# Attention and quantised FFN, one core: order planned with slack, half the stack transfers, moments in thirds, normalisations by GpSimd, two masks by TensorE

## Chip, core and metric

The kernel runs on one core of a Trainium2 chip. The metric is the device time of one execution in microseconds, the median of several runs. One more execution was profiled; the rows below come from it.

## What is computed

The reference is one post-norm transformer layer over x of shape (4, 2048, 256), in float32:

```python
q, k, v = heads(x @ Wq.T + bq), heads(x @ Wk.T + bk), heads(x @ Wv.T + bv)   # 16 heads of 16
att = softmax(where(tril, (q @ k.T) / sqrt(256), -inf))
x = layernorm(x + (att @ v) @ Wo.T + bo)
x_scale = max(amax(|x|, -1), 1e-6) / 127
x_q = clip(round(x / x_scale), -128, 127).astype(int8)
x = layernorm(x + (x_q @ weight_q.T) * x_scale * weight_scale + bias)
```

layernorm has no gain or bias and an epsilon of 1e-5.

## The kernel before

**Units.** The 8192 tokens are 16 blocks of 512 (n for projections, m for the work after attention). The 16 heads of each of the 4 batches form 4 groups of 4 heads, so there are 16 groups g. A group has 40 steps: for each chunk c of 512 queries (4 chunks), one step per tile of 128 keys that the causal mask leaves. Chunk c takes 4(c+1) steps, so 4, 8, 12 and 16.

**Three bf16 parts.** Queries and keys are split into three bf16 parts each, and six of the nine products are stacked along the contraction (`TERMS`): 96 rows of `q_stack` and `k_stack`, plus three rows that subtract the row maximum. `load_stacks` (L563) fetches them per group and chunk from DRAM with 12 transfers of 16 rows, all from SyncE's queue.

**Search, then steps.** Before the steps of chunk c of group g, a search must give the row maxima: 16(c+1) score tiles by TensorE (`sc` in `fill`, L837), each reduced by VectorE (`take_max`, L1015). A tile off the diagonal is a plain reduce (L1021); one on the diagonal first adds `causal` in a custom instruction that is followed by an accumulator read (L1024). Then `collect_max`, `split_max` on GpSimd, a transpose by TensorE, `copy_max_rows`, and two transfers (`rows_out`, `rows_in`) put the maxima into rows 96 to 98 of `q_stack`. The search of group g runs beside the steps of group g - 1 and ends 18 steps into g (`LATE`); for group 0 there are no steps to run beside.

**A step.** Four score tiles (`scores`, L881, three PSUM banks), four exponentials by ScalarE (`exp`, L946), on the diagonal a mask by GpSimd (`mask`, L686), and the product with the values (`times_v`, L892), which waits for that mask.

**Other work.** The projection of a block (`plan_projection`, L205) has eight pieces: two transposes of x, four of q and k, two of v; `evict_qk` (L1046, VectorE), `part0`, `rest`, `part1`, `part2` make the parts, on ScalarE and GpSimd. The blocks of batch b + 1 are planned from step 1 of group 4b on, a piece each 3.7 steps (L296 to L298). The final of a block (`plan_final`, L246) loads the denominators and the attention output, inverts, multiplies on GpSimd (`mult`, L718, which waits for two transfers), applies Wo, and does statistics (VectorE), the small arithmetic of the moments (`moments`, GpSimd, L726: 14 instructions in one piece), normalisation (`normalise`, ScalarE, L981), quantisation (`scaled`, `cap`), the FFN product, and the second layernorm. Block m's final starts 8 steps into the last group of its batch and 30 steps later for each following block; the last batch's finals are packed into group 15.

**Order.** Every engine runs a fixed list. `Plan.run` (L119) makes the lists by a simulation on the host: an engine takes the ready task with the lowest place; TensorE may not take a task whose place is more than 2 steps (`WINDOW`) above the lowest place among all its heads, ready or not. On the chip each engine executes its list in order and waits at a task whose input is late, with all that follows behind it. SyncE's issues are planned at 70 ns each.

## Time and profile before

| what | us |
|---|---|
| median of 3 runs (1883.40 to 1886.86) | 1885.59 |
| profiled execution | 1889.7 |
| its span, first to last instruction | 1887.9 |
| TensorE busy / VectorE busy / ScalarE busy / GpSimd busy | 1774.8 / 1601.9 / 1398.3 / 637.3 |
| first exponential of group 0 | 63.5 |
| first exponential of chunk 2 of group 0 | 134.1 |
| first exponential of chunk 3 of group 0 | 170.4 |
| first exponential of group 1 | 213.6 |
| last exponential of group 15 | 1823.5 |

Read it as three stretches: a start up to about 213, in which group 0 has its search alone, 15 groups of about 92 to 116 us, and an end of 64 us with the finals of the last blocks alone. TensorE's busy share counts matmuls whose ends are modelled, so a stretch that shows it full may still hold short pauses.

### The profile page before, as it was taken

Reading aid. Unit: us, or ns where it says so; the run is one execution under the profiler, and the core shown is the slowest. Engines: PE = TensorE matmul, PEld = TensorE weight load, DVE = VectorE, ACT = ScalarE, POOL = GpSimd, SP = SyncE. Lnnn points to the kernel's source line nnn. Section 1 sums busy time; section 2 is a strip of 40 time slices with the busy share of each in tenths; the row PEclk is TensorE's granted clock in tenths of the full one; section 3 lists DMA queues with packets and bytes.
Section 4 is the critical chain, followed back from the end, with each engine's and each line's share of the span. In section 5 each row is a group of like instructions: output and inputs, shape, how many; then the busy total and the mean of one; then the engine's idle time right before and its main releaser. Section 6 shows DMA issues by size and latency. Waiting matters only on the chain. (4 is left out here: it accounts for less than half of the span.)

```text
span 1887.9 us, 72246 instructions
## 1 busy us (share of the span) xinstructions
PE 1774.8 (94%) x29972; PEld 862.4 (46%) x29972; DVE 1601.9 (85%) x4124; ACT 1398.3 (74%) x2997; POOL 637.3 (34%) x1237
## 2 busy tenths in 40 slices
PE   7899999999899999999989999999989999999961
PEld 3334445555344444445444444445534454445421
DVE  4799888889899898889889898989989999999532
ACT  4347877777778788777777787877778777888861
POOL 5412213122335343331334262522232333311454
PEclk9989999999999999999999999999999999999975
DMA  7661413333243342415143351513233251401120
GB/s 228 184 138 63 132 57 89 98 90 101 62 111 113 86 137 70 148 59 122 40 105 101 106 153 41 131 68 98 84 87 86 62 114 39 130 15 38 44 86 29
DMA packets 168310, 176.72 MB, mean 94 GB/s; under 512 B 26992, under 2 KB 135024, under 8 KB 167984
## 3 DMA queue, kind: packets, MB, share of 16 engines
q1 hardware_dynamic: 166888, 171.42, 32.1%
q8 instruction: 237, 3.88, 0.9%
q14 instruction: 89, 0.73, 0.1%
q10 hardware_dynamic: 1096, 0.69, 0.1%
HBM read 103.61 MB, written 68.42 MB: 91 GB/s over the span
## 5 line engine op out<-in xcount | busy, mean ns | idle before, releaser
L950 ACT ACTIVATE probs<-banks 128x512 f32<-128x512 f32 (+3 forms) x2560 | 1194.6, 543 | 345.0 <-PE banks L796 338.2
L1021 DVE TENSOR_REDUCE max_part<-banks 128x1 f32<-128x512 f32 x1536 | 1001.6, 683 | 70.0 <-PE banks L796 64.2
L796 PE MATMUL banks<-q_stack,k_stack 99*32 99x512 bf16 (+3 forms) x10240 | 883.1, 350 | 12.2 <-ACT probs L950 7.0
L796 PE MATMUL banks<-k_stack,q_stack 96*32 96x512 bf16 (+3 forms) x10240 | 880.2, 352 | 9.8 <-DVE max_part L1021 3.6
L904 PE MATMUL banks<-probs,v_group 128*32 128x512 f32 (+3 forms) x5120 | 591.9, 532 | 26.8 <-POOL probs L690 26.1
L1024 DVE CUSTOM_DVE_ANT_0 masked_tile<-banks,causal 128x128 f32<-128x128 f32 (+3 forms) x1024 | 480.8, 483 | 44.3 <-PE banks L796 39.1
L796 PEld LDWEIGHTS banks<-q_stack,k_stack 99*32 99x32 bf16 x10240 | 298.7, 96 | 386.5 <-ACT probs L950 196.3
L796 PEld LDWEIGHTS banks<-k_stack,q_stack 96*32 96x32 bf16 x10240 | 301.7, 97 | 346.1 <-issue 131.9
L690 POOL TENSOR_SCALAR_AFFINE_SELECT probs<-probs 128x512 f32<-128x512 f32 x256 | 162.9, 638 | 723.3 <-ACT probs L950 692.4
L904 PEld LDWEIGHTS banks<-probs,v_group 128*32 128x32 f32 x5120 | 157.3, 110 | 107.8 <-POOL probs L690 38.8
L796 PE MATMUL banks<-xT,wT 128*32 128x512 f32 x1024 | 135.3, 618 | 0.4 <-ACT xT L962 0.4
L678 POOL TENSOR_TENSOR rest<-rest,parts 128x512 f32<-128x512 f32 x56 | 65.1, 1163 | 128.1 <-ACT parts L969 128.1
L683 POOL TENSOR_TENSOR parts<-rest,parts 128x512 bf16<-128x512 f32 x64 | 74.7, 1169 | 75.4 <-ACT parts L973 75.4
L796 PE MATMUL banks<-wT,xT 128*32 128x256 f32 x1152 | 74.6, 384 | 11.1 <-issue 11.1
L1024 DVE DVE_READ_ACCUMULATOR2_ANT max_part<- 128x1 f32 x1024 | 84.3, 82 | 0.0
L1050 DVE TENSOR_SCALAR rest<-banks,bqk 128x512 f32<-128x512 f32 x64 | 47.9, 749 | 39.2 <-PE banks L796 33.0
L985 ACT ACTIVATE z<-z,moment 128x256 f32<-128x256 f32 x112 | 64.4, 603 | 22.4 <-POOL moment L757 22.2
L969 ACT ACTIVATE parts<-rest 128x512 bf16<-128x512 f32 x64 | 40.5, 633 | 39.9 <-DVE rest L1050 39.4
L796 PE MATMUL banks<-wT,yT 128*32 128x256 f32 x896 | 58.5, 379 | 0.8 <-issue 0.5
L796 PEld LDWEIGHTS banks<-wT,xT 128*32 128x32 f32 x1152 | 40.6, 111 | 35.9 <-issue 18.8
L723 POOL TENSOR_TENSOR yT<-yT,inv 128x512 f32<-128x512 f32 x28 | 35.6, 1281 | 52.6 <-DMA yT<-y_scratch 26.3
L973 ACT ACTIVATE parts<-rest 128x512 bf16<-128x512 f32 x64 | 41.6, 650 | 14.4 <-POOL rest L678 7.6
(90 smaller groups left out, 829.8 us busy)
## 6 DMA issues: line engine op xcount, KB each, us to landing
q_stack<-q_parts SPq DMA_DIRECT2D x384, 64.0 KB, 3.0
k_stack<-k_parts SPq DMA_DIRECT2D x384, 64.0 KB, 3.1
v_scratch<-v_pad SPq DMA_DIRECT2D x32, 512.0 KB, 3.6
v_group<-v_scratch SPq DMA_DIRECT2D x64, 256.0 KB, 4.5
y_scratch<-o_sb SPq DMA_DIRECT2D x64, 256.0 KB, 4.3
q_parts<-parts SPq DMA_DIRECT2D x32, 384.0 KB, 3.0
k_parts<-parts SPq DMA_DIRECT2D x32, 384.0 KB, 3.5
x_in<-in_L_attn_x SPq DMA_DIRECT2D x18, 512.0 KB, 4.7
```

The source lines that it names most:

```text
L678: nc.gpsimd.tensor_tensor(out=rest[:, slot(u)], in0=rest[:, slot(u)], in1=parts[:, u, 0, :], op=ALU.subtract).then_inc(rest_ready, 1)
L683: nc.gpsimd.tensor_tensor(out=parts[:, u, 2, :], in0=rest[:, slot(u)], in1=parts[:, u, 1, :], op=ALU.subtract).then_inc(part2_ready, 1)
L690: nc.gpsimd.affine_select(out=tile, in_=tile, compare_op=ALU.is_ge, fill=0.0, base=0, pattern=[[0, HG], [1, P]], channel_multiplier=-1).th ...
L796: last = nc.tensor.matmul(out[lo:hi], left[:, lo:hi], right, **flags)
L904: last = nc.tensor.matmul(o_ps[h * VW:(h + 1) * VW, off:CH], v_group[g % 2][:, j, h, :], probs[:, s % PSLOTS, h, 0:w], start=(s in FIRST), ...
L950: nc.scalar.activation(probs[:, s % PSLOTS, h, 0:w], st_ps[t % PS_RING][:, 0:w], ACT.Exp, scale=SCALE).then_inc(exps_done, 1)
L969: nc.scalar.activation(parts[:, u, 0, :], rest[:, slot(u)], ACT.Copy).then_inc(part0_ready, 1)
L973: nc.scalar.activation(parts[:, u, 1, :], rest[:, slot(u)], ACT.Copy).then_inc(part1_ready, 1)
L985: nc.scalar.activation(z[s][:, t, :], z[s][:, t, :], ACT.Identity, bias=moment[:, which, 7, t:t + 1], scale=moment[:, which, 4, t:t + 1]). ...
L1021: last = nc.vector.reduce_max(slot, ps, AX_X)
L1024: last = nc.vector.tensor_tensor_reduce(out=masked_tile[:, BANK["sc", g, t], 0:keys], in0=ps[:, 0:keys], in1=causal[:, CH - keys:], scale= ...
L1050: nc.vector.tensor_scalar(rest[:, slot(u)], ring("qk", n, u), bqk[:, u:u + 1], None, ALU.add).then_inc(ring_taken[BANK["qk", n, u]], 1)
```

## The change

- **Order.** In `Plan.run` a task whose place is from 0 to 609 is planned as if its inputs came later by a number of ns that depends on its kind (`SLACK`); the 2-step window counts from the lowest place among the score, value and search tasks (`STEADY`) where there are such; after a task that is not in `URGENT`, an engine prefers one that is. SyncE's issues are planned at 430 ns each, counted per transfer. The projections of batches 1 to 3 start at step 14 instead of 1, a piece each 4.15 steps instead of 3.7.
- **Stacks.** The parts are kept in DRAM as (group, chunk, part, dimension, head, token), so that `load_stacks` needs 6 transfers (`RUNS`: three, two and one terms, the query part read repeatedly) instead of 12; `store_parts` needs two instead of one. For that the rows of Wq and Wk are permuted when they are copied, and the biases are loaded by 8 small transfers instead of 2.
- **Moments.** The 14 instructions are three tasks.
- **Normalisations.** Both move from ScalarE to GpSimd, as one tensor_scalar each (128 x 256).
- **Search mask.** In groups 0 and 1 (`ADDED_MASK`) TensorE adds the mask to a diagonal tile by one more product (`ident16` with `causal16`, 128 columns), and VectorE uses the plain reduce on the needed keys.
- **Evictions.** `evict_qk` of blocks 2 to 5 goes from VectorE to ScalarE.
- **Small.** The first score tile is planned after the copies of Wo and the FFN weight; TensorE starts after four constants instead of two.

```diff
+RUNS = [(0, 3), (3, 2), (5, 1)]
...
+STEADY = ("st", "pv", "sc")
+URGENT = STEADY + ("exp", "evict_out", "take", "collect", "copy_rows", "mask", "split")
...
+SLACK = dict(mult=6000, recip=5000, xb=5000, add_z=1500, z=2500, xn=3000, amax=2000, inv=1500, scaled=2500, cap=2000,
+             rT=2000, copy_rT=1000, ffn=1500, scale_ffn=1000, z2=1500, out=3000, xnb=2000, mom1=1500, mom2=1500,
+             scale=1500, xT=3000, copy_xT=600, qk=600, v=600, evict_qk=600, part0=600, rest=600, part1=600, part2=600,
+             evict_v=600, rows=800, split=300, load_y=0)
+RELAXED = (0, NSTEP * (GROUPS - 1) + 10)
...
+        return bool(lax.get(engine)) and head[3][0] not in URGENT, head[0]
...
-                lowest = min(h[0] for h in heads)
+                lowest = min([h[0] for h in heads if h[3][0] in STEADY] or [h[0] for h in heads])
...
+                    if RELAXED[0] <= place < RELAXED[1]:
+                        ready += SLACK.get(task[0], 0)
...
-    PLAN.add("sp", place, 70, dma_ns, task, needs)
+    PLAN.add("sp", place, ISSUE_NS * issues, dma_ns, task, needs)
...
+ACT_EVICTS = (2, 3, 4, 5)
...
-            on_act(a["xn"] + 0.5 * t, C, ("xn", m, t), [("mom1", m)], None, 2)
+            on_pool(a["xn"] + 0.1 * t, 400, ("xn", m, t), [("mom1", m, 2)])
...
-            on_act(a["out"] + 0.5 * t, C, ("out", m, t), [("mom2", m)], None, 2)
+            on_pool(a["out"] + 0.1 * t, 400, ("out", m, t), [("mom2", m, 2)])
...
-    on_pool(a["mom1"], 3600, ("mom1", m), [("bn1", m, t) for t in range(TPC)])
+    for part in range(3):
+        on_pool(a["mom1"], (1150, 2200, 1100)[part], ("mom1", m, part), [("bn1", m, t) for t in range(TPC)] + (
+            [("mom1", m, part - 1)] if part else []))
...
-    plan_projection(n, [NSTEP * G * b + 1 + (8 * j + k) * 3.7 for k in range(8)])
+    plan_projection(n, [NSTEP * G * b + 14 + (8 * j + k) * 4.15 for k in range(8)])
...
+ADDED_MASK = (0, 1)
...
-        on_sp(place, 3900, ("stacks", g, c), needs)
+        on_sp(place, 2900, ("stacks", g, c), needs, 2 * len(RUNS))
...
-                for term, pair in enumerate(TERMS):
-                    for stack, scratch, part in zip((q_stack, k_stack), qk_parts, pair):
-                        rows = scratch[g * HG * HD:(g + 1) * HG * HD, c, part].rearrange("(h d) t -> d h t", d=HD)
-                        sp.dma_start(stack[term * HD:(term + 1) * HD, g % 2, c], rows
-                                     ).then_inc(stack_loaded[g % 2][c], 16)
+                for first, terms in RUNS:
+                    rows = slice(first * HD, (first + terms) * HD)
+                    q_rows = qk_parts[0][g, c, TERMS[first][0]].unsqueeze(0).broadcast_to([terms, HD, HG, CH])
+                    sp.dma_start(q_stack[rows, g % 2, c], q_rows).then_inc(stack_loaded[g % 2][c], 16)
+                    sp.dma_start(k_stack[rows, g % 2, c], qk_parts[1][g, c, 0:terms].rearrange("s d h t -> (s d) h t")
+                                 ).then_inc(stack_loaded[g % 2][c], 16)
...
+            def normalise(m, t, which, done):
+                s, turn = set_of(m)
+                if t == 0:
+                    pool.wait_ge(affine_ready[which], m + 1)
+                nc.gpsimd.tensor_scalar(z[s][:, t, :], z[s][:, t, :], moment[:, which, 4, t:t + 1],
+                                        moment[:, which, 7, t:t + 1], ALU.mult, ALU.add).then_inc(done, 1)
...
+                    added = kc == c and a in ADDED_MASK
                     last = product(ps[:, 0:cols], q_stack[:KS, a % 2, c, h, i * P:(i + 1) * P],
-                                   k_stack[:KS, a % 2, kc, h, 0:cols], start=True, stop=True)
+                                   k_stack[:KS, a % 2, kc, h, 0:cols], start=True, stop=not added)
+                    if added:
+                        last = product(ps[:, i * P:cols], ident16[:], causal16[:], start=False, stop=True)
...
-                if kc < c:
-                    last = nc.vector.reduce_max(slot, ps, AX_X)
+                if kc < c or g in ADDED_MASK:
+                    last = nc.vector.reduce_max(slot, ps if kc < c else ps[:, 0:keys], AX_X)
```

## Rows read from the trace of the kernel before

**Rows 1.** page: span, then busy us, share, instructions by engine

```profile
span 1887.9 us, 72246 instructions
...
PE 1774.8 (94%) x29972; PEld 862.4 (46%) x29972; DVE 1601.9 (85%) x4124; ACT 1398.3 (74%) x2997; POOL 637.3 (34%) x1237
```

**Rows 2.** windows by stage: busy per engine (instructions), granted clock, DMA share, GB/s

```profile
0.00:63.00 63.00, 53.13 (x555) 24.62 (x559) 28.85 (x66) 22.65 (x37) 31.85 (x35) 0.97 0.76 238
...
63.00:213.00 150.00, 142.42 (x2150) 60.76 (x2142) 135.06 (x353) 87.02 (x184) 32.85 (x53) 0.92 0.40 105
...
213.00:320.00 107.00, 107.00 (x1796) 52.51 (x1796) 94.06 (x242) 83.60 (x181) 28.09 (x45) 1.00 0.31 94
...
426.00:533.00 107.00, 100.65 (x1748) 48.17 (x1743) 95.17 (x255) 81.61 (x178) 33.36 (x72) 0.97 0.32 84
...
1629.00:1721.00 92.00, 90.89 (x1604) 45.15 (x1600) 88.45 (x238) 76.19 (x168) 22.54 (x50) 1.00 0.20 58
...
1721.00:1824.00 103.00, 93.61 (x1552) 43.13 (x1544) 60.08 (x135) 85.64 (x186) 46.67 (x97) 0.97 0.19 61
...
1824.00:1888.00 64.00, 11.27 (x200) 6.94 (x200) 16.02 (x31) 16.93 (x31) 30.40 (x73) 0.57 0.15 47
```

**Rows 3.** who waited for whom, TensorE: us in total, times, longest us

```profile
PE banks L904 <- POOL probs L690: 26.1, 24, 4.5
```

**Rows 4.** timeline of GpSimd: start us, us, instruction [idle before, releaser]

```profile
511.41 1.26 POOL L723 TENSOR_TENSOR yT<-yT,inv 128x512 f32<-128x512 f32 x1 [8.50 <-DMA yT<-y_scratch]
```

**Rows 5.** timeline of TensorE: the first and the last of three waits

```profile
513.32 1.51 PE L904 MATMUL banks<-probs,v_group 128*32 128x384 f32 x8 [4.09 <-POOL probs L690]
...
1402.28 1.51 PE L904 MATMUL banks<-probs,v_group 128*32 128x384 f32 x8 [4.50 <-POOL probs L690]
```

**Rows 6.** windows, the ten microseconds around the first of them

```profile
510.00:520.00 10.00, 6.68 (x68) 2.58 (x72) 3.49 (x9) 3.58 (x8) 7.76 (x18) 0.66 0.20 49
```

**Rows 7.** timeline of TensorE, group 0: two sets of score tiles

```profile
109.67 0.35 PE L796 MATMUL banks<-q_stack,k_stack 99*32 99x128 bf16 x8
...
133.58 0.45 PE L796 MATMUL banks<-q_stack,k_stack 99*32 99x128 bf16 x8
```

**Rows 8.** groups of VectorE's instructions, 63 to 155: busy us, mean ns, idle before

```profile
L1021 DVE TENSOR_REDUCE max_part<-banks 128x1 f32<-128x512 f32 x96 | 61.9, 683 | 2.3 <-PE banks L796 2.2
...
L1050 DVE TENSOR_SCALAR rest<-banks,bqk 128x512 f32<-128x512 f32 x6 | 4.5, 751 | 5.3 <-PE banks L796 2.9 <-POOL parts L683 2.2
```

**Rows 9.** timelines, group 0: chunk 2's maxima collected, sent for; chunk 3's collected

```profile
114.76 0.19 DVE L1035 TENSOR_REDUCE neg_max<-max_part 128x16 f32<-128x48 f32 x1
...
121.34 0.24 ACTq L529 DMA_DIRECT2D q_stack<-max_scratch  x1
...
155.41 0.22 DVE L1035 TENSOR_REDUCE neg_max<-max_part 128x16 f32<-128x64 f32 x1
```

**Rows 10.** timeline of SyncE's queue: the last of the twelve transfers of one stack

```profile
36.64 0.43 SPq L572 DMA_DIRECT2D k_stack<-k_parts  x1
```

**Rows 11.** timeline of VectorE: the first eviction of a projection

```profile
17.18 0.75 DVE L1050 TENSOR_SCALAR rest<-banks,bqk 128x512 f32<-128x512 f32 x1 [6.36 <-PE banks L796]
```

**Rows 12.** groups of GpSimd's instructions by form: one input, and two inputs

```profile
L690 POOL TENSOR_SCALAR_AFFINE_SELECT probs<-probs 128x512 f32<-128x512 f32 x256 | 162.9, 638 | 723.3 <-ACT probs L950 692.4 <-PE banks L796 26.5 <-PE banks L809 4.0
...
L777 POOL TENSOR_TENSOR z<-yT,xb 128x512 f32<-128x512 f32 x28 | 35.7, 1278 | 32.2 <-DVE yT L1085 32.1
```

**Rows 13.** timeline of ScalarE: one block's four normalisations

```profile
1771.53 2.08 ACT L985 ACTIVATE z<-z,moment 128x256 f32<-128x256 f32 x4 [0.42 <-POOL moment L757]
```

**Rows 14.** timeline of VectorE: the accumulator read and the next reduce

```profile
76.47 0.08 DVE L1024 DVE_READ_ACCUMULATOR2_ANT max_part<- 128x1 f32 x1
...
76.47 0.68 DVE L1021 TENSOR_REDUCE max_part<-banks 128x1 f32<-128x512 f32 x1
```

**Rows 15.** timeline of VectorE: the cap alone, and beside GpSimd's addition

```profile
1781.43 0.68 DVE L1119 TENSOR_SCALAR r<-inv 128x1024 bf16<-128x1024 f32 x1
...
1833.45 1.77 DVE L1119 TENSOR_SCALAR r<-inv 128x1024 bf16<-128x1024 f32 x1 [1.93 <-ACT inv L993]
```

More of the change, by code:

```diff
@@ L145, in run @@
                     if ready <= now:
-                        if best is None or place < best[0]:
+                        if best is None or self.key(head, engine, lax) < self.key(best, engine, lax):
                             best = head
@@ L154, in run @@
                 place, busy, result, task, needs, opens, frees = best
+                lax[engine] = task[0] not in URGENT
                 kinds[task[0]].pop()
@@ L198, in on_pool, with on_sp @@
     PLAN.add("pool", place, ns, ns + 60, task, needs, None, frees)
-def on_sp(place, dma_ns, task, needs=()):
-    PLAN.add("sp", place, 70, dma_ns, task, needs)
+def on_sp(place, dma_ns, task, needs=(), issues=1):
+    PLAN.add("sp", place, ISSUE_NS * issues, dma_ns, task, needs)
+ACT_EVICTS = (2, 3, 4, 5)
 def plan_projection(n, places):
@@ L316 @@
         needs = [("stacks", g, c)] if t == 0 or MAXT[t - 1][0] != c else []
-        on_pe(places[t], cols * 0.4167 + 3, ("sc", g, t), needs, ("sc", g, t))
-        on_dve(places[t], cols * 1.043 + 65, ("take", g, t), [("sc", g, t)], ("sc", g, t))
+        diagonal = kc == c
+        on_pe(places[t], cols * 0.4167 + 3 + 56 * (diagonal and g in ADDED_MASK), ("sc", g, t), needs, ("sc", g, t))
+        on_dve(places[t], cols * 1.043 + (150 if diagonal and g not in ADDED_MASK else 65), ("take", g, t),
+               [("sc", g, t)], ("sc", g, t))
         if t in MAX_END:
@@ L724, in mult, with moments @@
                                         ).then_inc(yT_ready, 1)
-            def moments(m, which):
+            def moments(m, which, part):
                 turn, chain = 10 * m, moment_chain[which]
@@ L729, in moments @@
                 diff, both, mean, var, rstd, square, rate, shift = (moment[:, which, f] for f in range(8))
-                pool.wait_ge(stats_ready[which], TPC * (m + 1))
-                nc.gpsimd.tensor_tensor(out=diff, in0=mean_e, in1=mean_o, op=ALU.subtract)
-                nc.gpsimd.tensor_tensor(out=both, in0=m2_e, in1=m2_o, op=ALU.add)
-                nc.gpsimd.tensor_tensor(out=mean, in0=mean_e, in1=mean_o, op=ALU.add).then_inc(chain, 1)
-                pool.wait_ge(chain, turn + 1)
@@ L963, in copy_xT, with evict_qk @@
                                      ).then_inc(ring_taken[BANK["xT", n, i]], 1)
+            def evict_qk(n, u):
+                if n == ACT_EVICTS[0] and u == UNITS[0]:
+                    act.wait_ge(biases_loaded, 16 * (2 * G + 4))
+                    act.nop(nofuse=True)
+                wait_filled(act, "qk", n, u)
+                if count(n, u) > 2:
+                    act.nop(nofuse=True)
+                    act.wait_ge(part2_ready, count(n, u) - 2)
+                nc.scalar.activation(rest[:, slot(u)], ring("qk", n, u), ACT.Identity, bias=bqk[:, u:u + 1]
+                                     ).then_inc(ring_taken[BANK["qk", n, u]], 1)
             def part0(n, u):
```

137 lines of the change are left out of this document (82 added, 55 removed).

## The prediction

> **What bounds the kernel now.** I read the page first, then a table of windows, one for each stage, then the waits of TensorE, then the timelines where a wait or a pause stands. The page shows TensorE busy for 1774.8 of 1887.9 us and VectorE for 1601.9 [rows 1]; two engines near full mean that an average tells little, and the stages must be taken apart. The windows show three kinds of stage [rows 2].
>
> In the first, up to 213 us, group 0 is searched and computed. From 63 to 213, 150 us go by for one group; an ordinary one such as group 1 takes 107, and group 14, without projections or finals, 92. VectorE is busy for 135 of the 150, and TensorE's granted clock is 0.92: TensorE has pauses there and VectorE sets the pace. The second kind is the middle, where TensorE is full and VectorE at 88 to 96%. Group 3 is the odd one: no projections, little of finals, yet 107 us, with TensorE idle for 6 and a clock of 0.97. The third is the last group (103 us, ScalarE busy 85.6) and the end of 64 us, which is one block's chain of small steps at a clock of 0.57.
>
> Who waited for whom shows what the middle loses: TensorE waited 26.1 us, in 24 waits, for GpSimd's mask [rows 3]. The timeline of GpSimd shows why in group 3: it stood for 8.50 us at the multiplication of a final, whose input was still in a DMA, and the mask that TensorE needed was queued behind it [rows 4]. TensorE then stood for 4.09 us; the same wait comes back in groups 7 and 11, three in all, the last of 4.50 us [rows 5]. In the ten microseconds around the first the granted clock is 0.66, part of the time the lower level (1.2 of 2.4 GHz) after the standstill, which takes (1 - 0.66) x 10 = 3.4 us more of work [rows 6].
>
> In group 0 the order shows as a pause. Two sets of score tiles of chunk 1's last step ran at 109.67; the remaining two came at 133.58, 24 us later, after transposes and a query product of block 4 that the list put ahead of them [rows 7]. Chunk 2 cannot start before. Meanwhile VectorE ran the search of chunk 3, with six evictions of projections among it, 4.5 us [rows 8]. Chunk 2's maxima were collected at 114.76 and sent for at 121.34, chunk 3's were collected at 155.41 [rows 9].
>
> **The change part by part.** The sum is made against the profiled span of 1887.9 us. That execution took 1889.7, which is 4.1 above the median of 1885.6 (0.2%, about what a measurement of this kernel can tell from no change), so I subtract the sum from the median.
>
> (a) *Slack and true issue times.* Multiplications are planned 6 us later than their inputs, and SyncE's issues at 430 ns instead of 70 (the row has 0.43 us for one [rows 10]). Of the 8.50 us at which GpSimd stood, 6 go, and the wait of 4.09 with them. Three waits of 4.1 to 4.5, 13 us together, and their clock, 3 x 3.4 = 10: 23 us. What is late next there is the mask itself, behind its exponentials, which TensorE does not wait for in an ordinary group. Bounds: 0, where the block only moves, to -23. I take **-23**.
>
> (b) *Group 0.* The window now counts from the score and search tasks, and projections start at step 14, so nothing of block 4 stands ahead of chunk 1's last step. Chunk 2 can start when its maxima land, about 3 us after 121.34, 10 us before its 134.1. Chunk 3's search loses the 4.5 us of evictions (ScalarE takes those of blocks 2 to 5; it is busy 87 of 150 us there [rows 2]), so it is collected at 151 instead of 155.41, and its maxima need 9 to 10 us from there, as chunk 2's did from 114.76: 160. Chunk 2's own 36 us from 124 end at 160 too, against 170.4. That is 10 us; what is late next is VectorE, on both. I take **-8**; bounds 0 (another task takes the place) to -20 (VectorE stands idle for 34 of the first 63 us, and an earlier search of chunk 1 would use half of that).
>
> (c) *Half the transfers.* Six fewer issues of 0.43 us are 2.6 us for each of 64 stacks. TensorE waits for no stack now, so by themselves they are worth nothing; the cover is the search that runs a group ahead, and without it the 2.6 us would count in group 0's four chunks. They help (a), by bringing loads of the finals forward on SyncE's queue. One more store per part costs 0.43 us of that queue. **0**; bounds -3 to +2.
>
> (d) *The start.* Six more bias transfers, 6 x 0.43 = 2.6 us on SyncE, come before VectorE's and now ScalarE's first use. The first eviction, at 17.18, came out of a wait of 6.36 for TensorE [rows 11], which covers 2.6 us unless the biases now land last. **0**, at worst +2.6.
>
> (e) *Moments in thirds.* The 26.1 us without the three long waits are 13 us in 21 waits. The moments are a block of about 4.2 us in which a mask may have to wait; the longest third is planned at 2.2. Half of the masks' wait, less what comes from other causes: **-4**, bounds 0 to -13.
>
> (f) *Normalisations by GpSimd.* 128 instructions of 128x256 with one input. The trace has none; the nearest rows are a one-input select of 128x512 (638 ns, so about 320 for half) and a two-input addition of 128x512 (1278, so 640) [rows 12]. Between 41 and 82 us of GpSimd; I take 0.40 us each, 51 us, nearer the one-input row. GpSimd is busy for 637 of 1888, so the engine has room; but each may hold a mask for its length. On ScalarE four of them take 2.08 us [rows 13], so no block's chain gets longer. Cost on the path **+2**, bounds 0 to +26 (the waits for masks double).
>
> (g) *ScalarE's relief.* 128 x 0.52 = 67 us leave it and 16 evictions come. It waits for TensorE in the middle, so that is worth nothing there. In the last group, where it is busy 85.6 of 103, twelve normalisations are 6 us: **-3**, bounds 0 to -6.
>
> (h) *Mask by TensorE.* 128 tiles get four matmuls of 128 columns. Group 14 ran 1604 matmuls in 92 us [rows 2], 57 ns each at a mean of 435 columns (an estimate that counts the float32 ones the same): four of 128 columns are 4 x 57 x 128/435 = 67 ns, 8.6 us in all. Eight such ended 0.35 us after the first began [rows 7], so four are at most 0.17, 22 us. VectorE saves almost nothing: the accumulator read starts with the next reduce, in the same 0.01 us [rows 14]. More than half of both searches runs while VectorE is the bound and TensorE has pauses; the rest falls into group 1, which is full: **+3**, bounds 0 to +22.
>
> (i) *Projections later and wider.* A batch's 32 pieces took 118 steps and now take 133, so 6 pieces go into the fourth group of a batch, which had none. A piece is about 1.4 us of TensorE (group 1 takes 107 - 92 = 15 us more than group 14 for 10.8 pieces). Batches 2 and 3: 6 pieces, 8 us, leave full groups and come to groups 7 and 11, where I take 3 of them as free: -3 each. Batch 1's leave group 0 where TensorE isn't the bound: +2. **-4**, bounds -10 to +6.
>
> Sum: -23 - 8 + 0 + 0 - 4 + 2 - 3 + 3 - 4 = -37, so 1885.6 - 37 = **1849 us**. The end of 64 us keeps its chain.
>
> **The rivals.**
>
> *The blocks only move* (0.17). The order is still fixed; GpSimd stands at another late input. For it: the wait was for a DMA, and 2.5 of 8.5 us remain even by the plan. Against: it recurs at one place of each batch and from one cause. Then (a) is 0: 1849 + 23 = 1872.
>
> *GpSimd becomes the clog; slower* (0.11). Each normalisation sits in the same list as the masks. If each holds a mask for which TensorE already waits, for 0.64 us, all 128 cost 82 us. It decides from 37 / 0.64 = 58 of 128 on. With 90 of them: 1849 + 58 = 1907. For it: 24 of 256 masks are late already. Against: GpSimd idles for two thirds, and the product that needs a mask is planned 2.4 steps, some 6 us, after its step.
>
> *GpSimd slows VectorE* (0.08). The cap of a block took 0.68 us alone and 1.77 beside an addition on GpSimd [rows 15]. With more on GpSimd, all 16 caps may run so: 16 x 1.09 = 17 us on an engine that is nearly full: 1849 + 17 = 1866. The Trainium skill (GPSIMD Engine Reference, Key points) says that GpSimd shares its SBUF interfaces with VectorE and that instructions of VectorE in a two-port mode, or with two SBUF inputs, contend; by that rule the reduces from PSUM would not suffer, and the trace agrees in so far as the caps are long only beside GpSimd.
>
> *The order gives more* (0.15). Group 0's search starts earlier too, and short pauses of the middle, which a busy TensorE hides, go: (b) at -20, (e) at -13, (i) at -10, (g) at -6: 1849 - 30 = 1819.
>
> *Nothing in sum* (0.06). The front's gain and the blocks' are eaten by (f) and (h) at about 13 and 22: 1885.
>
> **How the numbers follow.** The forecast has 0.43, 1838 to 1862. Faster by over 0.2%: forecast, moved blocks, slowed VectorE, more = 0.83; within 0.2%: 0.06; slower: 0.11. The range 1814 to 1880 takes in the forecast, the first and third rivals and most of the fourth, some 0.8; the worst bounds of (f) and (h) together lie beyond.
>
> **What would show it.** Right: no wait of TensorE over 2 us for a mask in groups 3, 7 and 11, and a clock of 1.00 there; chunk 1's last step of group 0 without a pause, group 1's first exponential at 203 to 207 instead of 213.6; normalisations on GpSimd at 0.3 to 0.64 us; stacks in six transfers. Wrong: the total of TensorE's waits for masks stays near 26 us or grows; GpSimd stands long at some DMA; group 1 takes over 110 us; groups 4 and 8, with fewer projection pieces, don't get shorter.

## The result, and the profile after

| | before | after |
|---|---|---|
| median, us | 1885.59 | 1873.14 (5 runs) |
| ratio to before, 95% interval | | 0.9932 [0.9915, 0.9950] |
| profiled execution / its span | 1889.7 / 1887.9 | 1871.8 / 1870.0 |
| first exponential of group 0 / chunk 2 of group 0 / group 1 | 63.5 / 134.1 / 213.6 | 64.0 / 132.4 / 210.9 |
| last exponential | 1823.5 | 1804.4 |

The change is faster by 0.7%, 12.5 us where 37 were forecast: the sign is right, the range holds it, the size is a third. One of the five runs after took 2031.11 us at a granted clock of 0.86; the ratio leaves it out.

The page of the kernel after, to set beside [rows 1]: TensorE's busy time has not changed, ScalarE and VectorE have less, GpSimd has more.

```profile
span 1870.0 us, 72704 instructions
...
PE 1774.4 (95%) x30484; PEld 851.4 (46%) x30484; DVE 1592.5 (85%) x3980; ACT 1346.9 (72%) x2885; POOL 711.1 (38%) x1367
```

Its windows by stage, beside [rows 2, 6]: busy us of PE, PEld, DVE, ACT and POOL (instructions), granted clock, DMA share, GB/s. The fourth is group 3, the fifth group 4.

```profile
0.00:64.00 64.00, 49.17 (x586) 23.74 (x590) 25.83 (x44) 24.95 (x41) 31.51 (x36) 0.95 0.80 221
64.00:211.00 147.00, 142.14 (x2510) 65.85 (x2506) 129.23 (x250) 90.28 (x191) 33.22 (x52) 0.94 0.37 104
211.00:316.00 105.00, 104.86 (x1856) 54.67 (x1850) 90.38 (x220) 83.18 (x180) 23.03 (x41) 1.00 0.32 92
419.00:524.00 105.00, 104.14 (x1828) 49.63 (x1820) 95.32 (x246) 82.15 (x177) 35.98 (x66) 1.00 0.35 96
...
525.00:642.00 117.00, 113.79 (x1948) 50.51 (x1944) 105.35 (x275) 82.52 (x180) 55.36 (x110) 1.00 0.36 98
...
1805.00:1870.00 65.00, 12.81 (x200) 7.52 (x200) 15.86 (x31) 6.79 (x11) 39.11 (x83) 0.53 0.14 46
```

Group 3 has lost its standstill (idle 0.9 of 105 us, clock 1.00 instead of 0.97), but is only 1.2 us shorter: it holds more matmuls, 1828 against 1748. Group 4 has grown. The waits of TensorE, beside [rows 3] (total us, times, longest):

```profile
PE banks L862 <- ACT probs L1022: 7.5, 19, 1.0
...
PE banks L973 <- POOL probs L744: 3.6, 4, 2.0
```

The groups of GpSimd by form, beside [rows 4, 12, 13] (busy us, mean ns, idle before): GpSimd stood 12.4 us ahead of the multiplications in the whole run, where before (last line) it was 52.6. A normalisation takes 562 ns there.

```profile
L820 POOL TENSOR_SCALAR z<-z,moment 128x256 f32<-128x256 f32 x112 | 61.4, 562 | 0.4
...
L777 POOL TENSOR_TENSOR yT<-yT,inv 128x512 f32<-128x512 f32 x28 | 35.5, 1279 | 12.4 <-DMA yT<-y_scratch 7.7 <-DMA inv<-inv_scratch 4.8
...
L723 POOL TENSOR_TENSOR yT<-yT,inv 128x512 f32<-128x512 f32 x28 | 35.6, 1281 | 52.6 <-DMA yT<-y_scratch 26.3 <-DMA inv<-inv_scratch 17.2 <-ACT probs L950 9.0
```

To see where time went I split each span at the groups' first exponentials, and each stretch into counted work of TensorE and standstill, which is the rest: pauses, and the time that a lower clock adds. The work is an estimate: every matmul's columns at 2.4 GHz, float32 ones twice, products that fill a quarter of the array's columns a quarter. In groups 1 and 2, where TensorE is full, this leaves 7.4 of before's 212.5 us as standstill, so the estimate is near. Length, and standstill behind the stroke, in us (the runs are described below):

```
                  before        after         e9            e13           e16           e18           e8
to group 1        213.6/50.5    210.9/46.6    218.8/55.7    209.3/50.8    214.9/51.7    212.3/53.9    212.8/48.5
groups 1, 2       212.5/ 7.4    207.9/ 7.4    211.9/ 6.9    208.2/ 8.7    212.0/ 7.0    207.2/ 7.7    207.8/ 7.4
groups 3, 7, 11   319.8/44.6    316.4/16.4    287.6/18.0    320.2/14.5    289.7/16.1    316.4/16.3    350.0/44.4
groups 4, 8       231.3/13.2    234.8/21.4    237.0/16.4    227.1/18.6    230.9/13.0    235.1/21.7    225.0/16.5
groups 5,6,9,10   443.8/22.1    434.2/24.4    449.2/26.3    435.9/25.0    448.8/25.9    434.3/24.6    447.3/36.1
groups 12 to 15   402.5/43.5    400.2/39.1    396.2/35.3    398.8/39.6    397.9/38.3    401.8/40.7    409.3/50.3
end                64.4/58.2     65.6/59.5     65.2/59.0     65.5/59.3     68.0/61.8     58.8/52.6     61.1/54.9
all              1887.9/239.5  1870.0/214.8  1866.0/217.6  1865.1/216.6  1862.2/213.8  1865.9/217.4  1913.3/258.0
```

Before to after, the standstill fell by 24.7 us and the work grew by 6.8, which are the 512 added matmuls of the mask (512 x 128 columns / 2.4 GHz / 4 = 6.8). Groups 3, 7 and 11 lost 28.2 us of standstill, but got 24.8 of work from other groups; groups 4 and 8 stand 8.2 longer.

### The profile page after: what moved, and what is told of

Its sections match the earlier page's. It is cut to its first block and busy times, and to the rows that moved or that the text cites. A ratio compares the mean times of both kernels' runs of the same rounds, so it can differ in the third digit from the quotient of the medians.

```text
span 1870.0 us, 72704 instructions
## 1 busy us (share of the span) xinstructions
PE 1774.4 (95%) x30484; PEld 851.4 (46%) x30484; DVE 1592.5 (85%) x3980; ACT 1346.9 (72%) x2885; POOL 711.1 (38%) x1367
## 5 line engine op out<-in xcount | busy, mean ns | idle before, releaser
L1096 DVE TENSOR_REDUCE max_part<-banks 128x1 f32<-128x512 f32 (+3 forms) x1664 | 1050.8, 667 | 95.8 <-PE banks L862 88.3
L862 PE MATMUL banks<-k_stack,q_stack 96*32 96x512 bf16 (+3 forms) x10240 | 863.2, 350 | 13.1 <-DVE max_part L1096 7.1
L862 PE MATMUL banks<-q_stack,k_stack 99*32 99x512 bf16 (+3 forms) x10240 | 847.0, 349 | 12.6 <-ACT probs L1022 7.5
L1099 DVE CUSTOM_DVE_ANT_0 masked_tile<-banks,causal 128x128 f32<-128x128 f32 (+3 forms) x896 | 422.4, 482 | 54.4 <-PE banks L862 50.8
L862 PEld LDWEIGHTS banks<-k_stack,q_stack 96*32 96x32 bf16 x10240 | 297.8, 96 | 371.2 <-issue 174.4
L862 PEld LDWEIGHTS banks<-q_stack,k_stack 99*32 99x32 bf16 x10240 | 293.9, 96 | 369.7 <-ACT probs L1022 199.6
L973 PEld LDWEIGHTS banks<-probs,v_group 128*32 128x32 f32 x5120 | 157.3, 110 | 76.1 <-issue 12.8
L732 POOL TENSOR_TENSOR rest<-rest,parts 128x512 f32<-128x512 f32 x56 | 65.2, 1165 | 77.8 <-ACT parts L1052 77.7
L1099 DVE DVE_READ_ACCUMULATOR2_ANT max_part<- 128x1 f32 x896 | 73.0, 81 | 0.0
L820 POOL TENSOR_SCALAR z<-z,moment 128x256 f32<-128x256 f32 x112 | 61.4, 562 | 0.4
L862 PEld LDWEIGHTS banks<-wT,xT 128*32 128x32 f32 x1152 | 40.2, 113 | 37.0 <-issue 18.1
L862 PEld LDWEIGHTS banks<-xT,wT 128*32 128x32 f32 x1024 | 32.9, 113 | 47.9 <-issue 36.4
L1178 DVE BATCH_NORM_STATS2 stats<-z 128x6 f32<-128x256 f32 x112 | 46.3, 418 | 1.2 <-POOL z L841 1.1
```

Of the source, the lines that this page charges most:

```text
L732: nc.gpsimd.tensor_tensor(out=rest[:, slot(u)], in0=rest[:, slot(u)], in1=parts[:, u, 0, :], op=ALU.subtract).then_inc(rest_ready, 1)
L820: nc.gpsimd.tensor_scalar(z[s][:, t, :], z[s][:, t, :], moment[:, which, 4, t:t + 1], moment[:, which, 7, t:t + 1], ALU.mult, ALU.add).the ...
L862: last = nc.tensor.matmul(out[lo:hi], left[:, lo:hi], right, **flags)
L973: last = nc.tensor.matmul(o_ps[h * VW:(h + 1) * VW, off:CH], v_group[g % 2][:, j, h, :], probs[:, s % PSLOTS, h, 0:w], start=(s in FIRST), ...
L1096: last = nc.vector.reduce_max(slot, ps if kc < c else ps[:, 0:keys], AX_X)
L1099: last = nc.vector.tensor_tensor_reduce(out=masked_tile[:, BANK["sc", g, t], 0:keys], in0=ps[:, 0:keys], in1=causal[:, CH - keys:], scale= ...
```

## The experiments

Ratios are to the kernel before on the same chip; the change has 0.9932. A ratio in us is 1885.6 times its distance from 1 (the change: -12.8). Each edit makes a new order of everything behind it: group 0's first exponential alone lies between 61.4 and 67.6 us in the kernels with six transfers per stack. So a difference of 2 or 3 us need not come from the part that was edited.

**The parts undone singly.** First the slack.

```diff
-RELAXED = (0, NSTEP * (GROUPS - 1) + 10)
+RELAXED = (0, 0)
```

> The changed kernel with no kind of task planned late (the span of places with slack is empty); all else as changed. Theory S (slack took away TensorE's long waits for a mask): the waits for masks rise from 3.6 us to 16 or more, groups 3, 7 and 11 go from 105.5 to about 113 us, and the time rises from 1873 by 15 to 25, to 1888 to 1898. Rival R1 (SyncE's true issue times, or the moments in thirds, did it): the waits for masks stay under 8 us and the time within 5 us of 1873.

1875.45 us, 0.9940 [0.9922, 0.9959]. Waits for the mask rise to 13.9 us in 10, none over 3.5; groups 3, 7 and 11 grow to 112.3 to 112.7, and 4 and 8 fall to 111.4 and 111.8. GpSimd stands at the multiplications again:

```profile
L777 POOL TENSOR_TENSOR yT<-yT,inv 128x512 f32<-128x512 f32 x28 | 35.5, 1279 | 45.8 <-DMA inv<-inv_scratch 26.8 <-DMA yT<-y_scratch 19.1
```

So in groups 3, 7 and 11 the slack does what (a) says: it takes away stands of 5.0 to 6.5 us at six multiplications, three waits of TensorE of 2.8 to 3.5 us, and 20.9 us of the three groups' length. But groups 4 and 8 are 11.6 longer with it, and in sum it is worth 1.5 us by the ratios (5.1 by the profiled spans), not 20. Theory S has the place but not the time, rival R1 the time but not the waits.

The added products of the mask:

```diff
-ADDED_MASK = (0, 1)
+ADDED_MASK = ()
```

> The changed kernel with the mask of all searches by VectorE again (no group gets it from TensorE). Theory S (TensorE paces even the first two groups, so that 128 more products of 128 columns cost their 6.8 us): 1866 to 1870. Rival R2 (VectorE paces the start and the plain reduce relieves it): 1873 to 1880, with group 1's first exponential later than 210.9 us.

1871.18, 0.9913 [0.9898, 0.9928]: -3.6 us against the change by the ratios, inside the intervals. Of the 6.8 us of work, half comes back.

The projections' places:

```diff
-[NSTEP * G * b + 14 + (8 * j + k) * 4.15 for k in range(8)]
+[NSTEP * G * b + 1 + (8 * j + k) * 3.7 for k in range(8)]
```

> The changed kernel with the projections of batches 1 to 3 planned from step 1 on, 3.7 steps apart, as before. Theory S (the projections' TensorE work moved into groups 3, 7 and 11 and used up what the vanished waits had freed; total work is conserved): groups 7 and 11 fall from 105.5 to about 97, groups 4 to 6 and 8 to 10 rise by 2 to 3 each, group 0 is not shorter; time 1870 to 1878. Rival R3 (the later start of the projections is itself the gain): 1880 or more, with group 0 above 150 us again.

1881.62, 0.9969 [0.9957, 0.9981], +7.0 us. Groups 3, 7 and 11 fall to 95, groups 5, 9 and 13 rise to 120.4, 120.5 and 111.3, and group 0 takes 152.2: rival R3, by both of its signs. Undone singly, this is the largest gain beside the planner's. What it is alone, e13 below shows.

Both normalisations back on ScalarE (`on_act` and `nc.scalar.activation` in place of `on_pool` and `nc.gpsimd.tensor_scalar`):

> The changed kernel with both normalisations on ScalarE again. Theory S (they are worth nothing where ScalarE waits for TensorE anyway, 3 to 5 us in group 15): 1873 to 1879. Rival R4 (GpSimd, now busy for 55 of the 117 us of groups 4 and 8, is what lengthened these): groups 4 and 8 fall from 117 to 114 or less and the time to 1862 to 1868.

1875.18, 0.9935 [0.9920, 0.9950]: no change in sum, out of two that cancel. Rival R4 fell, as groups 4 and 8 come down only to 115.9. The end falls to 58.2 us; groups 12 to 14 rise by 8.6, where TensorE's waits for ScalarE's exponentials grow (13.2 us in all instead of 7.5).

The window of the front:

```diff
-                window = FRONT_WINDOW if lowest < 0 else WINDOW
+                window = FRONT_WINDOW if lowest < 18 else WINDOW
```

> The changed kernel, but TensorE's queue keeps its wide window of the front until the lowest place of its steady work is 18 instead of 0. Theory W: in group 0 the narrow window, which comes on when the search for group 0 passes place 0, holds the steps of chunk 1 back (no exponential between 108.3 and 121.4 us in the changed kernel). Then the pause goes, chunk 2's first exponential comes near 122 instead of 132.4, group 1's first one 3 to 6 us before 210.9, and the time is 1867 to 1870. Theory V: VectorE's search for groups 0 and 1 sets the end of the front. Then chunks 1 and 2 start earlier all the same, but group 1's first exponential stays within 1 us of 210.9, and the time is 1872 to 1874.

1873.22, 0.9928 [0.9912, 0.9944]. The timelines of ScalarE's exponentials, first the change, then this run (start, us, idle before):

```profile
108.75 0.60 ACT L1022 ACTIVATE probs<-banks 128x512 f32<-128x512 f32 x1 [0.92 <-PE banks L862]
122.09 0.60 ACT L1022 ACTIVATE probs<-banks 128x512 f32<-128x512 f32 x1 [12.73 <-PE banks L862]
```

```profile
110.17 2.03 ACT L1022 ACTIVATE probs<-banks 128x512 f32<-128x512 f32 x4 [0.93 <-PE banks L862]
112.65 0.94 ACT L1022 ACTIVATE probs<-banks 128x256 f32<-128x256 f32 x3 [0.45 <-PE banks L862]
114.51 2.75 ACT L1022 ACTIVATE probs<-banks 128x512 f32<-128x512 f32 x7 [0.93 <-PE banks L862]
118.84 0.28 ACT L1022 ACTIVATE probs<-banks 128x128 f32<-128x128 f32 x1 [1.58 <-PE banks L862]
127.30 1.09 ACT L1022 ACTIVATE probs<-banks 128x512 f32<-128x512 f32 x2 [4.82 <-PE banks L862]
```

The pause of 13 us in chunk 1, in which TensorE ran tiles of chunk 3's search, is gone, so the window held it, and chunk 2 starts at 127.3 instead of 132.4. Group 1 starts at 213.0 instead of 210.9, with 1.6 of that from a later start of group 0. Chunk 3's search ends at 155.7 (149.6 in the change): what the steps won, the search lost. Steps of group 0 that run earlier bring nothing: theory V in time.

The last four blocks normalised by ScalarE, twelve by GpSimd (`if m < 12` in both places):

> The changed kernel with both normalisations of the last four blocks (12 to 15) on ScalarE, of the other twelve on GpSimd. Theory E: GpSimd's normalisations cost only behind the last exponential, where ScalarE is free and GpSimd has the moments and the products with the inverted denominators queued behind them. Then the end is 58 to 59 us instead of 65.6 (as with all on ScalarE), groups 12 to 14 keep 106.9, 99.4 and 97.1, and the time is 1865 to 1867. Rival D: the transfers of the last inverted denominators set the end, and its 58 us with all on ScalarE came from blocks finished earlier. Then the end is 64 us or more and the time 1871 to 1874.

1868.40, 0.9898 [0.9881, 0.9914]: 6.4 us better than the change, and the end is 58.9, as theory E has it. The timelines of GpSimd at the end show why, the change first, then this run, then the kernel before. The multiplication of block 15 is `xT<-xT`; `z<-yT,xb` are the two sums of block 14.

```profile
1821.86 2.49 POOL L841 TENSOR_TENSOR z<-yT,xb 128x512 f32<-128x512 f32 x2 [4.71 <-DVE yT L1160]
1825.22 0.20 POOL L786 TENSOR_TENSOR moment<-stats 128x4 f32<-128x4 f32 x1 [0.87 <-DVE stats L1178]
...
1828.48 2.48 POOL L777 TENSOR_TENSOR xT<-xT 128x512 f32<-128x512 f32 x2
```

```profile
1823.33 1.26 POOL L843 TENSOR_TENSOR z<-yT,xb 128x512 f32<-128x512 f32 x1 [5.59 <-DVE yT L1170]
1825.28 2.48 POOL L779 TENSOR_TENSOR xT<-xT 128x512 f32<-128x512 f32 x2 [0.69 <-DMA xT<-inv_scratch]
1827.72 1.27 POOL L843 TENSOR_TENSOR z<-yT,xb 128x512 f32<-128x512 f32 x1
```

```profile
1840.11 2.48 POOL L777 TENSOR_TENSOR z<-yT,xb 128x512 f32<-128x512 f32 x2 [5.44 <-DVE yT L1085]
...
1847.81 2.49 POOL L723 TENSOR_TENSOR xT<-xT 128x512 f32<-128x512 f32 x2
```

In the change the multiplication stands behind block 14's sums and most of its moments and starts 24.1 us after the last exponential; in e6 it lies between the sums and starts 18.2 after it. From its start to the end of the span it is 40.1 to 42.2 us in all 20 kernels of this study, so the end goes with its place in GpSimd's list. But GpSimd's normalisations didn't put it late: before, with all of them on ScalarE, it started 24.3 us after the last exponential too. It started 17.5 to 18.2 after it in the five kernels that have both thirds of the moments and the last normalisations on ScalarE (e4, e6, e12, e14, e18), and 21.0 to 26.7 after it in all others. So e6 shows a gain that the end had to give, not a loss that the change had made. A version that only moves the multiplication wasn't tried.

Twelve transfers per stack, one for each term and operand:

```diff
-RUNS = [(0, 3), (3, 2), (5, 1)]
+RUNS = [(t, 1) for t in range(6)]
```

> The changed kernel with twelve transfers per stack instead of six (each of one term, same bytes in all, same layout in the scratch). Theory P: the transfers' bytes, not their issues, pace the five stacks ahead of group 1, and later SyncE has time to spare; only the first stack's issues lie ahead of group 0. Then group 0's first exponential comes 2 to 4 us later, the rest stays, and the time is 1873 to 1877. Rival Q: SyncE's 24 issues per group hold up the finals' loads. Then GpSimd waits for its inputs again (over 15 us in all against 7.7 and 4.8), and the time is 1880 or more.

1875.02, 0.9934 [0.9918, 0.9951]: no change, as theory P has it. But group 0 started at 57.6 us instead of 64.0, against my expectation. In the DMA view of 48 to 60 us the row maxima (last column: us from issue to landing) pass sooner; the change first, then this run.

```profile
max_scratch<-max_rows ACTq DMA_DIRECT2D x1, 12.0 KB, 5.9
```

```profile
max_scratch<-max_rows ACTq DMA_DIRECT2D x1, 12.0 KB, 4.5
```

The moments in one piece:

```diff
-    for part in range(3):
-        on_pool(a["mom1"], (1150, 2200, 1100)[part], ("mom1", m, part), ...
+    on_pool(a["mom1"], 4450, ("mom1", m, 2), [("bn1", m, t) for t in range(TPC)])
```

> The changed kernel with each moment chain as one piece again (same instructions, 4450 ns planned for the piece). Theory H (term e of the prediction): a whole chain of some 5 us on GpSimd stands ahead of masks and splits, and thirds took 4 us off TensorE's waits. Then the time is 1876 to 1879, and the waits for the mask grow from 3.6 us to 8 or more. Rival N: with the planner knowing late inputs, a mask is never due right behind a chain, and the thirds bring nothing. Then 1872 to 1874, waits for the mask under 5 us.

1871.37, 0.9922 [0.9908, 0.9935]; waits for the mask 4.3 us in 2, one of 3.8. Rival N: the thirds bring nothing, as long as GpSimd normalises.

Evictions of blocks 2 to 5 back on VectorE (`ACT_EVICTS = ()`):

> The changed kernel with the four blocks 2 to 5 evicted from q and k by VectorE again instead of ScalarE. Theory V: VectorE's search sets the pace of groups 0 and 1, and 16 evictions of some 0.6 us more lie on it. Then group 1's first exponential comes 4 to 8 us later than 210.9, and the time is 1876 to 1880. Rival C: TensorE, with ScalarE's exponentials, sets the pace of group 0 once the search has its lead. Then group 1's first exponential moves by less than 2 us, and the time is 1872 to 1875.

1872.60, 0.9930 [0.9917, 0.9942]; group 1 starts at 213.0, 1.4 of the 2.1 us later with group 0. Rival C: they bring nothing.

**What the planner does.** All moves kept, and with them urgent first and the window, but no slack and 70 ns per issue.

```diff
-ISSUE_NS = 430
+ISSUE_NS = 70
...
+RELAXED = (0, 0)
```

> The changed kernel with no slack and with 70 ns planned for each issue of SyncE, so that the planner believes its inputs as it did before; all moves of work stay. Theory K: knowing that inputs are late, by either way, is what took the long waits for the mask away. Then TensorE again waits over 15 us for the mask in three long waits in groups 3, 7 and 11, and the time is 1880 to 1888. Rival L: the projections' later places took them away, as they spread the work of those groups. Then the waits for the mask stay near the 13.9 us in 10 without slack, none over 4 us, and the time is 1873 to 1877.

1909.45, 1.0118 [1.0099, 1.0137]: theory K, and slower than either expected. TensorE's waits, TensorE's timeline at the longest of them, and GpSimd's just before:

```profile
PE banks L973 <- POOL probs L744: 37.6, 16, 5.8
```

```profile
977.85 1.08 PE L973 MATMUL banks<-probs,v_group 128*32 128x256 f32 x8 [5.84 <-POOL probs L744]
```

```profile
968.11 1.28 POOL L777 TENSOR_TENSOR yT<-yT,inv 128x512 f32<-128x512 f32 x1 [7.63 <-DMA yT<-y_scratch]
```

It is the pattern of [rows 4, 5] again. Three more of the long waits (5.7, 5.1 and 3.9 us) stand behind an addition of a final, `xb<-xb,bo_all`, for whose x in a transfer GpSimd waits 7.10, 6.45 and 5.12 us. So the moves with the old issue times make the kernel 22 us slower, though urgent first and the window are in it, and issue times and slack together are worth 35. The issue times alone are worth 34: e1 differs from this run in them alone (0.9940 against 1.0118). How they do it in this order is open, as GpSimd's waits for the transfers of the finals fall only from 75.2 us to 64.5, while TensorE's for masks fall from 37.6 to 13.9.

Now the other way round: the kernel before, with the planner's edits alone: issue times with twelve per stack, slack, urgent first, and the window, which the prediction counted in (b).

> The kernel before with the planner's edits alone: the slack, 430 ns for each issue of SyncE (twelve per stack, as that kernel has), urgent work first, and the window against the steady work; no transfer, normalisation, mask or projection is moved. Theory A (term a of the prediction): the three long waits for the mask go, and with them 13 us of waits and up to 10 us of clock; groups 3, 7 and 11 come down by some 7 us each, and the time is 1860 to 1868. Theory M: the planner only pays with the moved work, and without it the late inputs' work is pushed into the next group, where TensorE then stops for ScalarE. Then groups 4 and 8 grow by what 3 and 7 lose, and the time is 1880 to 1892. If the two parts simply added up (the moves with the old planner +22 us, the whole -12.5), it would be 1851.

1866.24, 0.9890 [0.9877, 0.9904], -20.7 us: theory A, and better than the whole change. Its waits for the mask, and its windows of group 0 and group 3:

```profile
PE banks L922 <- POOL probs L708: 4.0, 6, 1.7
```

```profile
60.00:219.00 159.00, 151.42 (x2218) 66.41 (x2220) 137.08 (x356) 89.97 (x191) 35.68 (x55) 0.90 0.43 110
...
431.00:527.00 96.00, 95.01 (x1700) 46.42 (x1696) 90.60 (x242) 78.90 (x173) 22.07 (x52) 1.00 0.27 76
```

Groups 3, 7 and 11 come down by 32 us together (26.6 of standstill, the rest of work that other groups now do), and group 0 takes 8 more.

Without the slack (issue times, urgent first and window only):

> The kernel before with the planner's edits but for the slack: 430 ns for each issue of SyncE, urgent work first, the window against the steady work; nothing is moved. Theory I: knowing when SyncE's transfers really land is what takes the long waits for the mask away. Then groups 3, 7 and 11 are below 100 us, no wait for the mask is over 3 us, and the time is within 4 us of 1866. Rival S: the slack does it, and in the changed kernel it was only doubled by the later places. Then groups 3, 7 and 11 stay over 104 us, with waits for the mask of 4 us and more, and the time is 1876 to 1888.

1869.95, 0.9905 [0.9892, 0.9919], -17.9: theory I in time, though groups 3, 7 and 11 are at 100 and the waits for the mask at 7.9 us in 15, none over 1.7. GpSimd hardly stands at the multiplications any more:

```profile
L732 POOL TENSOR_TENSOR yT<-yT,inv 128x512 f32<-128x512 f32 x28 | 35.7, 1294 | 4.5 <-DMA inv<-inv_scratch 4.2
```

The slack adds less than 3 us, with overlapping intervals. Urgent first and the window weren't tried on this kernel without the issue times; in e8 they did not keep the long waits away.

**Single parts on top of the planner.** The later places alone:

> The planner's edits alone, as in e9, and beside them only the projections' later, wider places. Theory G: the later places are a gain of their own, as with the other moves (8.5 us): group 0 comes down from 158.5 to some 148 us, groups 3, 7 and 11 go up from 95.9 to some 105, groups 5, 6, 9 and 10 come down by 4 each, and the time is 1856 to 1862. Then the other moves lose 11 to 17 us against it. Rival F: the places only repair what the other moves break, and alone they shift work from group 0 and from groups 5 and 9 into 3, 7 and 11 without a sum. Then the time is 1864 to 1869, and the other moves lose some 7 us.

1867.00, 0.9888 [0.9873, 0.9904]: rival F. Group 1 starts 9.5 us earlier than in e9 (209.3 against 218.8), and groups 3, 7 and 11 take 32.6 us more, while groups 4 and 8 take 9.9 less and 5, 6, 9 and 10 take 13.3 less. So the work that leaves other groups comes back in a stretch where TensorE is full.

Both normalisations by GpSimd alone:

> The planner's edits alone, as in e9, and beside them only both normalisations of all blocks by GpSimd. Theory N: they lengthen the end by GpSimd's queue (from 65.2 us, where the end already waits for VectorE and GpSimd, by 0 to 2) and take GpSimd's time from the early projections in groups 5, 9 and 13 (116, 115.3 and 101.6 us with the planner alone, 120 and 111 in e3). Then the time is 1872 to 1878. Rival O: GpSimd has the room (34% busy with the planner alone), ScalarE wins 0.5 us of TensorE's waits per block, and the time is 1862 to 1867.

1864.19, 0.9882 [0.9868, 0.9895]: rival O, though the end is 2.8 us longer. TensorE's waits for exponentials fall from 7.3 to 3.2 us and for masks rise from 4.0 to 8.9.

The mask by TensorE alone:

> The planner's edits alone, as in e9, and beside them only the mask of the searches for groups 0 and 1 by TensorE's 128 added products. Theory T: TensorE sets the pace from group 0 on (its counted columns grow by 6.8 us), and VectorE's search, relieved by nothing that shows, gives little back. Then group 1's first exponential comes 2 to 6 us later than the planner's 218.9, and the time is 1868 to 1873. Rival U: VectorE's search sets the front, the products lie in its waits, and group 1's first exponential comes at 215 to 219; the time is 1863 to 1867.

1870.36, 0.9902 [0.9886, 0.9918], +2.3 us with overlapping intervals; group 1 starts at 217.6, not later. Neither theory has both of its signs.

**Two undone together.** Places and normalisations (e3 and e4):

> The changed kernel with two parts undone at once: the projections at their early places, as in e3, and both normalisations on ScalarE, as in e4. Theory J: GpSimd's normalisations take the time in which its masks and halvings of the early projections have to run, so that the early places are dear only with them. Then groups 5, 9 and 13 fall from 120.4, 120.5 and 111.3 us to some 116, 115 and 102 (as with the planner alone), and the time is 1866 to 1871, 10 to 15 below e3. Rival Z: the two are independent; the normalisations on ScalarE shorten the end by 7 us and lengthen group 13. Then 1880 to 1884.

1873.68, 0.9929 [0.9916, 0.9941], 7.5 us below e3, of which 6.0 in the end; group 5 falls to 117.5, but groups 9 and 13 stay at 120.7 and 109.9. The time lies between the ranges of J and Z, and the gain is at the end, where Z has it: J is not borne out.

Start and end:

> The changed kernel with the last four blocks normalised by ScalarE, and with group 0's stacks (still six transfers each) planned as twelve, so that the front has the order of the run with twelve transfers and the later groups that of the changed kernel. Theory O: the order of the front, not the number of transfers, gave that run its early start (group 0's first exponential at 57.6 us against 64.0) and group 1's at 205.2. Then group 0 starts at 57 to 59, group 1 at 204 to 207, the end is 58 to 59 us, and the time is 1860 to 1864. Rival X: the smaller transfers of that run let the row maxima through the queues sooner (4.5 us from issue to landing against 5.9), and with six the start falls back to 63 to 65. Then 1866 to 1869.

1866.28, 0.9892 [0.9877, 0.9908]. The end is 59.7 us; group 0 starts at 62.6, row maxima 5.7 us on their way. Near rival X: the same order with six transfers doesn't start as early as with twelve.

The mask's products and the end's normalisations undone:

> The changed kernel with the mask's products taken out again and the last four blocks normalised by ScalarE. If the two costs add up (2 us from e2, 5 from e6), the time is 1865 to 1868, the end 58 to 60 us, and the parts left (half the transfers, thirds, evictions, places, twelve blocks on GpSimd) bring nothing against the planner alone (1866). If those parts bring what the forecast gave them (some 10 us in all), it is below 1860. If the front loses again by another order what the mask's products cost, as in e2 (66.8 us to the first exponential against 64.0), it is 1868 to 1870.

1864.05, 0.9883 [0.9869, 0.9898], 9.2 us better than the change, as e2 and e6 add up to (3.6 + 6.4). With e16 it is the fastest measured; both beat both kernels. Against e9 it is the same (0.9890): half the transfers, thirds, evictions, later places and twelve blocks on GpSimd bring nothing in sum, though the end is 6.4 us shorter than e9's (58.8 against 65.2). So elsewhere they lose some 5 us. (Its profiled execution lies 3.5 us above its median.)

## Why the prediction was right in part and wrong in size

**The step that failed** is the sum beside (a): the moves of work were added to the planner's gain as gains of their own, -14 in all, and came to +8. Of the 24 us that are missing in the total, (b), (e) and (i), forecast at -16 and worth nothing by e10, e11 and e13, are the largest part.

**(a), -23: the size held, the reason half.** The planner's edits alone gave -20.7 [-23.2, -18.1] (e9). The three waits went, and the clock came back to 1.00 in group 3, as the prediction read it from [rows 3 to 6]. But the time doesn't hang on "6 of the 8.50 us go" by slack: without slack -17.9 are left (e15), and with slack undone in the change only 1.5 are lost (e1). The 430 ns carry most of it. In the order of before, with urgent first and the window beside them (e15), GpSimd stands 4.5 us at the multiplications instead of 52.6. In the changed order they alone are worth 34 us (e8 against e1), though it still stands 45.8 us there until the slack comes.

**(b), -8: wrong, the term that missed by most.** Group 1's first exponential was forecast at 203 to 207 and came at 210.9. Chunk 2 was to start at 124 us and started at 132.4. Block 4's transposes and products, which I named from [rows 7], had only 5.6 us of TensorE in those 24 us, and nearly all the rest went to the search's own tiles. In the change such tiles fill a pause of 13 us without block 4, and e5 shows that the window put them there. And an earlier group 1 isn't worth its difference: e13 starts it 9.5 us sooner than e9 with the same time, as the postponed projections are then done where TensorE is full. I counted the front's gain in full and the work that it postpones only in (i).

**(i), -4: 0** (e13). Its own test, shorter groups 4 and 8, failed against before: they grew from 115.4 and 115.9 to 117.2 and 117.6. On the planner alone they did get shorter, by 9.9 us together. But the 3 us that I took as free in each of groups 7 and 11 weren't there: groups 3, 7 and 11 took 32.6 us more and lost only 3.5 of standstill. The 7 us in e3 are repair: with the other moves made, early places cost more than they do alone; which of the moves makes it so e14 didn't settle.

**(e), -4: 0** (e10). The short waits for masks, from which I took half, had gone with the planner (4.0 us left in e9).

**(c), 0: right in sum** (e7, no difference, out of an earlier start and longer groups). **(d), 0:** group 0 starts 0.5 us later, with the other moves of the front in it; (d) wasn't tried by itself.

**(f) and (g), +2 and -3:** an instruction took 562 ns, not the 400 that I took near the one-input row; the bounds of 320 and 640 hold it. On the planner alone both terms together are -1.5 us (e16), near the forecast's -1. The end kept its chain nearly, as forecast: 65.6 us against 64.4. That 6.4 us could be had there by another place of block 15's multiplication (e6) isn't in the forecast.

**(h), +3: right**, 2.3 (e17) and 3.6 (e2). The work is 6.8 us; the estimate of 8.6 was high.

So of -37 the planner's part came in at -21, and what was forecast at -14 beside it came to +8 (0.9932 against 0.9890). The mask's products cost 2 to 4 of it; the other moves cost the rest, 4 to 6, which the intervals of e2 and e9 don't tell from nothing. Which of them costs it no run singles out. The undoings don't add up, as e3 and e13 show.

The rivals: *the blocks only move* hit the total (1872) for a wrong reason, as (a) was not 0. *GpSimd becomes the clog* fell: waits for masks are 3.6 us. *The order gives more* fell with (b), (e) and (i). *Nothing in sum* fell, as the interval leaves out 1. *GpSimd slows VectorE* fell as well: the groups of VectorE by form show the cap at 690 ns (762 before) and the plain reduce at 683 ns, as before. The 51 plain reduces that lay at least half beside a normalisation took 682 ns. No cap lay beside one, so what that would cost isn't shown.

```profile
L1194 DVE TENSOR_SCALAR r<-inv 128x1024 bf16<-128x1024 f32 x14 | 9.7, 690 | 1.7 <-ACT inv L1069 1.7
...
L1096 DVE TENSOR_REDUCE max_part<-banks 128x1 f32<-128x512 f32 x1568 | 1022.7, 683 | 90.4 <-PE banks L862 83.2 <-PE banks L860 0.8
```

The Trainium skill (GPSIMD Engine Reference, Key points) lets GpSimd contend with VectorE in two-port modes or with two SBUF inputs; the reduces, which read PSUM, didn't slow beside the normalisations (682 against 683 ns), in agreement.

**Open:** why standstill in groups 4 and 8 (8.2 us more than before) comes with the later places (18.6 us in e13 and 21.7 in e18, but 12.8 in e3). The slack has a part in it: without it some 15 us are left (e1).

## What to carry to other kernels

Give a planner true issue times before moving any work: that edit alone was worth 34 us in the changed order, and the planner's edits were worth more without the moved work (20.7 us) than with it (12.8). Where the engine that sets the end is full, starting a stage earlier by postponing work is no gain: count the work where it comes back. And test each part of a bundle on top of the part that works, not only by undoing it: undone singly, parts here looked neutral or good that had no worth of their own.

## What was not expected of the hardware

In the same order, with twelve smaller transfers per stack instead of six, a 12 KB transfer issued beside them from ScalarE's queue landed after 4.5 us instead of 5.7, and group 0 started 5.0 us sooner (e7 against e12; one profile each). The landing is only 1.2 of the 5.0 us; e7 was ahead by 2.1 already when the maxima were collected. Over all kernels of this study the ranges touch: it landed after 2.5 to 4.7 us with twelve and 4.6 to 6.2 with six, and group 0 started at 57.5 to 63.5 and at 61.4 to 67.6. The Trainium skill (Perfetto Trace Analysis, DMA Optimizations) says that splitting transfers may let some start sooner; the start agrees, the total shows nothing of it.
